# Split halves given out by estimated clocks, and a last step that opens with rows 5 and 6

**Trace summary.** One profiled execution on the slowest core, in us unless ns is written; L12 is line 12 of the kernel. 1 busy time (PEld: TensorE's weight loads), 2 busy tenths in 40 slices (PEclk: granted clock), 3 DMA queues, 4 the chain that ended last, 5 costly groups with the idle time before them and its releaser, 6 DMA issues.

```text
span 962.0 us, 8786 instructions
## 1 busy us (share of the span) xinstructions
PE 827.1 (86%) x2760; PEld 512.7 (53%) x2760; DVE 662.8 (69%) x1021; ACT 499.7 (52%) x602; POOL 101.4 (11%) x119
## 2 busy tenths in 40 slices
PE   0087797798898998899899999899989998999996
PEld 0032342343343464556565666567767766777774
DVE  0521521613514477798989898978898988889996
ACT  6343043042040553848373636368796754679782
POOL 2000000000000000000000100000011100424532
PEclk9999999999999999999999999999999999999999
DMA  8999999999999999999999999899999999798790
GB/s 361 420 420 420 420 419 420 421 419 420 418 417 421 418 419 417 421 419 418 420 384 409 371 401 369 348 344 422 419 417 405 399 410 387 284 399 344 283 346 33
DMA packets 56492, 372.82 MB, mean 388 GB/s; under 512 B 6400, under 2 KB 6400, under 8 KB 12544
## 3 DMA queue, kind: packets, MB, share of 16 engines
q1 hardware_dynamic: 56448, 372.27, 95.1%
HBM read 368.05 MB, written 4.19 MB: 387 GB/s over the span
## 4 chain that ended last, share of the span: by engine, by line
PE 45%; DMA 27%; DVE 16%; issue 5%; ACT 5%; SPq 1%; POOL 0%; POOLq 0%; DVEq 0%; ACTq 0%
DMA slot<-adj_dram 15%; DMA slot<-flat_dram 12%; PE prod L537 11%; PE prod L550 7%; PE prod L552 6%; PE prod L554 6%; PE resident L537 6%; DVE slot_r L640 6%; PE resident L550 3%; ACT slot L849 2%; PE resident L554 2%; PE resident L552 2%; DVE part L632 2%; ACT hi L842 2%; DVE acc L648 2%
## 5 line engine op out<-in xcount | busy, mean ns | idle before, releaser
L842 ACT ACTIVATE hi<-slot 128x1024 fp32r<-128x1024 f32 x224 | 230.5, 1053 | 164.3 <-PE prod L554 63.1
L640 DVE TENSOR_TENSOR slot_r<-slot,hi 128x1024 fp32r<-128x1024 f32 x224 | 270.6, 1238 | 48.9 <-ACT hi L842 48.5
L537 PE MATMUL prod<-slot,y 128*128 128x512 f32 x592 | 271.6, 600 | 26.0 <-DMA slot<-adj_dram 22.5
L849 ACT ACTIVATE slot<-slot 128x2048 f32<-128x2048 f32 (+3 forms) x122 | 172.3, 1413 | 231.0 <-DMA slot<-flat_dram 230.8
L537 PEld LDWEIGHTS prod<-slot,y 128*128 128x128 f32 x592 | 111.5, 192 | 152.5 <-issue 144.2
L648 DVE TENSOR_TENSOR acc<-acc,prod 128x512 f32<-128x512 f32 x151 | 101.7, 680 | 115.3 <-PE prod L537 103.2
L537 PE MATMUL resident<-slot,y 128*128 128x512 f32 x288 | 132.6, 597 | 18.3 <-DMA slot<-adj_dram 18.3
L550 PE MATMUL prod<-hi,y_hi 128*128 128x512 f32 x274 | 127.9, 467 | 8.7 <-DVE slot_r L640 8.6
L552 PE MATMUL prod<-slot_r,y_hi 128*128 128x512 f32 x330 | 130.4, 395 | 0.0
L554 PE MATMUL prod<-hi,y_lo 128*128 128x512 f32 x274 | 107.6, 393 | 0.0
L537 PEld LDWEIGHTS resident<-slot,y 128*128 128x128 f32 x288 | 53.2, 191 | 77.5 <-issue 75.3
(11 more groups left out here) (93 smaller groups left out, 713.2 us busy)
## 6 DMA issues: line engine op xcount, KB each, us to landing
slot<-adj_dram SPq DMA_DIRECT2D x256, 1024.0 KB, 12.3
slot<-flat_dram SPq DMA_DIRECT2D x87, 1024.0 KB, 13.4
y<-x_dram SPq DMA_DIRECT2D x16, 256.0 KB, 6.6
slot<-x_dram SPq DMA_DIRECT2D x16, 256.0 KB, 9.8
out_dram<-slot SPq DMA_DIRECT2D x16, 256.0 KB, 9.0
lam_sb<-lam_dram SPq DMA_DIRECT2D x1, 0.5 KB, 2.9
```

The source lines that it names most:

```text
L537: mm = pe.matmul(bank(x), y[:, p, k * D:(k + 1) * D], slots[b.slot][:, k * W:(k + 1) * W], start=(begins and done == 1), stop=(last and do ...
L640: nc.vector.tensor_tensor(slots_r[b.slot][:, cols], slots[b.slot][:, cols], hi_part(n, F32), ALU.subtract).then_inc(lo_ready, 1)
L842: nc.scalar.activation(hi_part(n), slots[b.slot][:, h * HALF:(h + 1) * HALF], ACT.Copy).then_inc(hi_ready, 1)
L849: ins = nc.scalar.activation(part_of, part_of, ACT.Copy, accum_out=flat_sum[:, b.r, k, j:j + 1])
```

**Timings so far.**

| what | value |
|---|---|
| time, median of 3 (lowest to highest) | 962.88 us (962.45 to 964.46) |
| the profiled execution: its time, its span | 963.83 us, 962.0 us |
| TensorE matmul busy | 827.1 us (86%) |
| VectorE busy | 662.8 us (69%) |
| ScalarE busy | 499.7 us (52%) |
| transfers | 372.82 MB, 388 GB/s on average |
| granted TensorE clock, mean | 0.989 |

**Computes.**

```python
lambda_max = 1.0 + relu(lambda_)
alpha = (2.0 * lambda_max - 2.0) / lambda_max
beta = 2.0 / lambda_max
Ak = alpha * I + beta * adj
row_sum = Ak.sum(axis=1)
d_inv_sqrt = row_sum ** -0.5            # inf becomes 0
A = d_inv_sqrt[:, None] * Ak * d_inv_sqrt[None, :]
x = layernorm(x + A @ x, axis=-1)       # over the 128 features
```

**Modification.** The quota per step is gone. A new function walks the program with an estimated clock for the transfers, ScalarE, VectorE and TensorE, and gives each product the number of split halves (0, 1 or 2) with which its estimated end comes first; older columns keep two. The last step opens with rows 5 and 6 (before: from row 9 on, by number). The three parts of row 15's chain on VectorE (scale, `y`, parts of `y`) follow the low halves of the last step's first, second and third product, and the scales of all rows follow the fifth. The last step's rotating panels alternate between two of three banks counted from the first one's number, and the third serves for turning.

```diff
--- before.py
+++ after.py
@@ -32,6 +32,18 @@
 STATS_LAG = 4
 NORM_LAG = 9
 LOAD_US = 2.49
+PLAIN_US = 1.73
+SPLIT_US = 1.41
+HI_US = 1.06
+LO_US = 1.2
+GATHER_US = 0.65
+FLAT_US = 2.1
+SUM_US = 2.75
+MARGIN_US = 0.3
+FIRST_FINAL = (5, 6)
+DEFERRED = ("scale", "ready", "parts")
+FINAL_CHAIN = {0: "scale", 1: "ready", 2: "parts"}
+SCALES_AT = 4
 FLAT_FROM = 11
 WIDE_FROM = 11
 WIDE_SLOTS = 2
@@ -107,7 +119,7 @@
         if t >= 0:
             below = [Item(r, [Block(r, t)]) for r in range(row, np_)]
         if row == np_:
-            again.sort(key=lambda x: (x.r < np_ - RESIDENT - 2, x.r))
+            again.sort(key=lambda x: (x.r not in FIRST_FINAL, x.r < np_ - RESIDENT, x.r))
         self.held, self.below, self.again = held, below, again
         self.items = held + below + again
         self.order = self.arrange()
@@ -137,7 +149,7 @@
         at = max(i for i, e in enumerate(order) if e[0] == "sum") + 1
         if self.below:
             at = max(at, 4)
-        out, todo = order[:at] + [("fold", row)], ["rows", "scale", "ready"]
+        out, todo = order[:at] + [("fold", row)], ["rows", "scale", "ready", "parts"]
         for e in order[at:]:
             out.append(e)
             if e[0] == "mul" and todo:
@@ -158,6 +170,7 @@
                 kept[(b.r, b.c)] = b
         self.number()
         self.place()
+        self.split()
 
     def choose(self, np_):
 
...
+    def split(self):
+
+        self.halves, self.split_end, self.plain_end = [], {}, {}
+        self.wide_half = None
+        last_t = self.steps[-1].t
+        dma, act, dve, pe = 5.0, 0.0, 0.0, 0.0
+        ended, finished, landed, y_at, parts_at, scaled_at = {}, {}, {}, {}, {}, {}
+        half_end, taken = [], [0.0] * len(self.gathers)
+        seen = [0]
+        self.estimate = {}
+
+        def land(b):
+            nonlocal dma
+            dma = max(dma, ended.get(b.prev, 0.0) + 0.3) + LOAD_US
+            landed[b] = dma + 1.0
+
+        def gather_to(count):
+            nonlocal dve
+            while seen[0] < count:
+                x = self.gathers[seen[0]]
+                dve = max(dve, finished[x]) + GATHER_US
+                taken[seen[0]] = dve
+                seen[0] += 1
+
+        def chain(kind, r):
+            nonlocal dve, pe
+            if kind == "fold":
+                dve = max(dve, flat_end) + 0.5
+                if r >= 1:
+                    x = self.last_lower[r]
+                    if x.g is not None:
+                        gather_to(x.g + 1)
+                    dve = max(dve, finished[x]) + 0.65
+                scaled_at[r] = dve
+            elif kind == "rows":
+                pe = max(pe, scaled_at[r] + 0.1) + 0.5
+                finished[self.row_user[r]] = pe + 0.2
+            elif kind == "scale":
+                gather_to(self.row_user[r].g + 1)
+                dve += 0.7
+                self.estimate[r] = dve
+                scaled_at[r] = dve + 1.3
+            elif kind == "ready":
+                dve = max(dve, scaled_at[r]) + 0.8
+                y_at[r] = dve
+            elif kind == "parts":
+                dve += 1.0
+                parts_at[r] = dve
+
+        def choose(b, st, first):
+            nonlocal act, dve, pe
+            oldest = st.t if st.ups else st.t - 1
+            begin = max(pe, landed[b])
+            if first and first.g is not None and self.bank_free(first) > 0:
+                begin = max(begin, taken[self.bank_free(first) - 1])
+            best = None
+            for n in ((2,) if b.c < oldest else (0, 1, 2) if b.c >= SPLIT_FROM else (0,)):
+                a, v, p = act, dve, begin if n == 2 else max(begin, y_at[b.c])
+                p += PLAIN_US * (2 - n)
+                ends = []
+                for i in range(n):
+                    m = len(half_end) + i
+                    bufs = HI_BUFS + (2 * WIDE_SLOTS if st.t >= WIDE_FROM else 0)
+                    old = (half_end + ends)[m - bufs] if m >= bufs else 0.0
+                    a = max(a, landed[b], old) + HI_US
+                    v = max(v, a + 0.1) + LO_US
+                    p = max(p, v + MARGIN_US, parts_at[b.c]) + SPLIT_US
+                    ends.append(p)
+                if best is None or p < best[0]:
+                    best = p, a, v, n, ends
+            pe, act, dve, n, ends = best
+            half_end.extend(ends)
+            ended[b] = pe
+            if n and self.wide_half is None and st.t >= WIDE_FROM:
+                self.wide_half = len(self.halves)
+            for h in range(2 - n, 2):
+                b.halves.append((h, len(self.halves)))
+                self.halves.append(2 * b.m + h + 1)
+            if n:
+                self.split_end[b.c] = 2 * b.m + 2
+            if n < 2:
+                self.plain_end[b.c] = 2 * b.m + 2
+
+        flat_end = 0.0
+        for st in self.steps[:-1]:
+            for kind, e in st.order:
+                if kind == "sum":
+                    land(e)
+                    if e.flat:
+                        act = flat_end = max(act, landed[e]) + FLAT_US
+                        ended[e] = act
+                    else:
+                        dve = max(dve, landed[e]) + SUM_US
+                        ended[e] = dve
+                elif kind == "mul":
+                    for b in e.blocks:
+                        if b not in landed:
+                            land(b)
+                        choose(b, st, e if b is e.blocks[0] else None)
+                    finished[e] = pe + 0.2
+                    if e.g is not None:
+                        gather_to(e.g - LAG + 1)
+                elif st.t < last_t - 1 or kind not in DEFERRED:
+                    chain(kind, e)
+        final = self.steps[-1]
+        items = [e for _, e in final.order]
+        blocks = [(e, b) for e, x in enumerate(items) for b in x.blocks]
+        ends = {e: q for q, (e, _) in enumerate(blocks)}
+        for q, (e, b) in enumerate(blocks):
+            if b not in landed:
+                land(b)
+            choose(b, final, items[e] if b is items[e].blocks[0] else None)
+            if q in FINAL_CHAIN:
+                chain(FINAL_CHAIN[q], last_t)
+            if q == SCALES_AT:
+                gather_to(self.first_final)
+                dve += 1.8
+            for f, end in ends.items():
+                if end == q:
+                    finished[items[f]] = pe + 0.2
+                if end + LAG == q and items[f].g is not None:
+                    gather_to(items[f].g + 1)
+                if end + TURN_LAG == q:
+                    pe += 0.45
+                if end + STATS_LAG == q:
+                    dve += 2.25
+                if end + NORM_LAG == q:
+                    act += 1.65
+        self.estimate["end"] = pe + 9
...
@@ -264,9 +374,7 @@
 
     def bank_free(self, x):
 
-        if x.g >= self.first_final:
-            return max(self.first_final, x.g - (BANKS - 2))
-        return x.g - (BANKS - 1)
+        return x.g - (BANKS - 1) if x.g < self.first_final + 2 else x.g - (BANKS - 2)
 
     def place(self):
         last = [None] * SLOTS
...
@@ -450,7 +559,8 @@
             return acc[:, j * W:(j + 1) * W]
 
         def turned(e):
-            return resident[:, :512] if e >= 4 and e % 2 == 0 else prod[:, (BANKS - 1) * 512:BANKS * 512]
+            j = plan.turn_bank
+            return resident[:, :512] if e >= 4 and e % 2 == 0 else prod[:, j * 512:(j + 1) * 512]
 
         def wait_load(eng, b):
             eng.wait_ge(slot_loaded[b.slot], 16 * b.round)
@@ -701,6 +811,8 @@
                 dve.wait_ge(x_centred, r + 1)
                 v = by_k(y[:, r % 2, :])[:, :, 1:]
                 nc.vector.tensor_tensor(v, v, d.unsqueeze(2).to_broadcast([P, K, D - 1]), ALU.mult).then_inc(y_ready, 1)
+
+            def parts(r):
                 if r >= SPLIT_FROM:
                     dve.wait_ge(y_ready, r + 1)
                     if r in LATE_Y:
@@ -754,22 +866,36 @@
                             gather_to(e.g - LAG + 1)
                     elif kind == "fold":
                         fold(e)
+                    elif st.t == LAST - 1 and kind in DEFERRED:
+                        continue
                     elif kind == "scale":
                         scale(e)
                     elif kind == "ready":
                         ready(e)
-
-            dve.wait_ge(y_ready, NP)
-            link(nc.vector.tensor_tensor(eps[:, :], d_all[:, :], d_all[:, :], ALU.mult))
-            link(nc.vector.tensor_scalar(eps[:, :], eps[:, :], alpha, 1.0, ALU.mult, ALU.add))
-            link(nc.vector.reciprocal(eps[:, :], eps[:, :]))
-            link(nc.vector.scalar_tensor_tensor(nbr[:, :], d_all[:, :], beta, eps[:, :], ALU.mult, ALU.mult))
-            link(nc.vector.scalar_tensor_tensor(eps[:, :], eps[:, :], EPS, eps[:, :], ALU.mult, ALU.mult))
-            nc.vector.tensor_scalar(eps[:, :], eps[:, :], 1e-37, None, ALU.max).then_inc(scales_ready, 1)
-            dve.wait_ge(scales_ready, 1)
```

(41 more changed lines are left out.)

**After the run.** Faster: a run takes 1.3% less time than it did.

| | before | changed |
|---|---|---|
| time, median (lowest to highest) | 963.67 us (962.45 to 964.52) | 950.62 us (949.79 to 951.54) |
| the profiled execution's span | 962.0 us | 949.8 us |
| split halves in the whole program | 292 | 288 |
| of them in steps 3 to 10 | 152 | 141 |
| VectorE busy, TensorE busy | 662.8, 827.1 us | 652.9, 824.0 us |

The ratio is 0.9866, with a 95% interval of 0.9848 to 0.9883: 13.05 us faster. Of the 12.2 us between the two spans 9.1 us came out of TensorE's idle time and 3.1 us out of its busy time; VectorE has 9.9 us less to do.

What follows compares the result with a forecast made beforehand. The prediction took TensorE and VectorE to limit the kernel in turn where the change acts, with both nearly full in the last stretches. It summed 962.9 - 6.7 + 2 - 3 = 955.2 us and predicted 955 us, range 945 to 964 us.

Steps and rivals of the forecast that it cites:

- The term of 6.7 us for the hole at the head of the last step: Head of last step: deferred chain removes most of TensorE's 5.1 us wait plus 1.6 us lost to the lower clock.
- 4.7 us forecast with what it gives back: Last step: the 6.7 us expected from filling the hole, with 2 us given back for the moved chain.
- The term of 3 us for better placed halves: 480 to 780 us: placing split halves where VectorE has time recovers a third of TensorE's 9.5 us wait, about 3 us.
- stretches in which the transfers set the pace can gain nothing: Where transfers set the pace, placing split halves by estimated clocks was claimed to bring no gain.
- The 2 us given back in the last step: Last step: the deferred chain's operations move into a stretch where VectorE is nearly full, costing 2 us.
- The way to the other side: Estimates miss real engines; halves pile up on late VectorE, ten more waits, 12 us, about 968 us; slower: chance 0.18.

**Why the time was foretold and the reason was not.**

The forecast was 955 us (945 to 964) and the measured time 950.6 us. The time lay in the range, and that was in part luck: its largest term failed, a small one was several times too small, and an effect that it did not have was as large as the term that failed.

- **Main cause.** Two parts of the diff, of about equal worth, keep TensorE from waiting for low halves (the low parts of split halves, which VectorE makes for TensorE). With both of them and the last step opened as before, the kernel took 950.1 us, so the new opening added nothing to the measured result. With only the second, the two operations that make the parts of `y` put one product later, it took 957.5 us, 6.8 us less than before. The first, the choice of the halves by estimated clocks, is worth another 7.4 us on top; without the later parts it was not tried. It acts in the middle of the kernel: from row 7's scale to row 11's TensorE's idle time falls from 8.8 to 0.4 us and its busy time by 3.2 us, and row 11's scale comes 13.1 us sooner (657.20 for 670.27 us), against 1.7 us with the parts alone.
- **The term of 6.7 us for the hole at the head of the last step failed.** The forecast said that the deferred chain (row 15's scale, its `y` and the scales of all rows, on VectorE) would let the first low halves go first, so that most of the hole would go. The chain did go behind, but 4.3 us of waiting stayed, and the first twelve matmuls, 0.43 us apart where 0.23 us is the upper level's pace, cost about 2.4 us more: by this estimate the hole was 6.7 us, as before. The granted clock of 780 to 820 us, 0.91, would give more, but part of that low stretch lies inside the wait. The wait had changed hands, from VectorE's chain to the transfer of the first block. With 14 us of lead TensorE had come to the block before it landed, and the rows' own `x` stood ahead of it in the queue: 4 MB, about 10 us at 419 GB/s, issued over 21.4 us, 12.8 of them waits for free places. With those loads moved behind, the wait went and the kernel took 945.2 us. Moved without the new opening they gave next to nothing (949.8 against 950.1 us): the block and the chain each hold the first product up by 4 to 5 us, and both have to go. In a run with the new opening and the old quota of halves TensorE came to the block after it had landed, and there the mechanism of the forecast held: the longest wait was 0.8 us, and the opening was worth 4.1 us on top of the later parts (957.5 to 953.4 us), against 4.7 us forecast with what it gives back.
- **The term of 3 us for better placed halves was mis-sized.** It was taken as a third of the waits on the resident banks, 9.5 us. The choice of halves is worth 7.4 us at the end (957.5 to 950.1 us), and its lead in the middle is larger still. Of the 9.5 us 6.3 went, and not a third. The forecast also left out the waits on the other banks (4.2 us in the same stretch of 480 to 780 us) and the clock, which came back together with them; with the parts alone later the clock came back too, and only 0.65 us with it. How many halves a step has and where they stand both count: with the same numbers spread evenly, 6.0 of 13.1 us of lead were kept, and the kernel took 953.3 us. That stretches in which the transfers set the pace can gain nothing was nearly right: up to row 7, at 480 us, the lead is 1.5 us.
- **The effect that was not in the forecast** is the second part of the main cause. In the kernel before, the parts of `y` stand directly ahead of a low half for which TensorE waits 2.1 us in step 11; with the parts later it waits 0.35 us, and the lead grows from 2.9 to 5.9 us from row 12 to row 13.
- **The 2 us given back in the last step were about right in size, by another way.** From its first product to the end it takes 167.45 us, 164.72 before. Of these 2.7 us some 0.7 are the slower start (2.4 us lost to the low clock, 1.7 before, both estimated from the pace of the matmuls). The rest has the size of a wait at the end: TensorE waits 3.1 us for VectorE's addition before it turns a panel, 0.9 us before. It waits 3.1 us in every run with the new opening and 0.8 to 0.9 us in every run with the old one.
- **The way to the other side did not open.** The clocks did not pile halves on a late VectorE: from 240 to 660 us the waits for low halves fell from 19.9 to 1.9 us, while those for transfers rose from 10.3 to 16.5 us.

The pieces add up. Parts later 6.8 us, the choice of halves 7.4 us on top, the opening 4.1 us on top of the parts (957.5 to 953.4 us): 18.3 us. Measured were 13.1 us, and 19.0 us once the block was there in time, each known to about 1.6 us. So some 5 us of the gain were lost to one late block. The issuing engine also stood for 17.8 us ahead of the load of row 13's `x`, in a stretch with few transfers (337 GB/s from 660 to 720 us); what that costs by itself was not tried.

The Trainium skill, in Perfetto Trace Analysis, section Optimizing Scalar/DVE Operations, says that where these engines aren't saturated but cause bubbles on others, breaking up instructions may let work be completed sooner. The condition is met in the trace of before (VectorE 160.2 of 180 us busy while TensorE waited 8.8 us for it). Here fewer low halves and another order of whole operations were the remedy; no run here broke up an instruction.

**What to carry to other kernels.**

Two engines that are each busy for nine tenths still lose time to each other, so give optional work to the stretches in which its engine is free, and not evenly. Where two kernels are compared by stretches of equal time, compare them by equal work too: here VectorE was busy equally long in the same 180 us, but had 10.4 us less to do for the same rows. A lead won early counts only as long as the transfers of the next stage are ahead too: look at what stands in the queue before the block that will be needed first. A wait that stays nearly the same in length after a change may have another releaser; follow it back engine by engine before calling the change worthless.

**What was not expected of the hardware.**

A wait can cost half as much again as its length. After the wait of 4.30 us the first twelve matmuls of the last step start about 0.43 us apart (782.91, 783.34, 783.77 us), those from 787.51 us on 0.23 us apart: the lower and the upper of the clock's two levels, 1.2 and 2.4 GHz. They took 5.2 us, and at the upper pace 2.8 us would have done: 2.4 us beside the wait, by this estimate. In the three runs in which TensorE waits at most 0.9 us at a time in 780 to 820 us, the granted clock there is 1.00. Not every wait is followed by a low clock: in 540 to 660 us before the change, with waits of up to 2.8 us, it is 0.97, and with only the parts later, with waits of up to 2.8 us as well, it is 1.00.
